# Identity built on GpSimd, packed bias rows, and chain 0's first z on VectorE behind chain 1's statistics

## The diff under test

The identity is no longer loaded but built on GpSimd by `affine_select`; a narrow copy of it is loaded later for the selector. The bias rows of all four kinds stand in 32 partitions, their rests in the next 32, in one 128x128 tile; the three GpSimd operations that prepared them are replaced by two on VectorE, placed after chain 1's z and before the second ternary weight. In the first stage chain 0's z moves from ScalarE to VectorE (and `shift` goes away), the statistics of chain 1 stand ahead of chain 0's denominator and reciprocal, both absolute sums read the turned weights, and ScalarE's `z_hi` of chain 0 stands ahead of the second absolute sum. In the last stage chain 1's means and its `sd` are done by halves, the first half's means ahead of chain 0's z. The excerpt leaves out declarations of tiles and semaphores.

```diff
@@ -38,12 +38,13 @@
 LN1S, LN1B, LN2S, LN2B, BV, B1 = (LAYERS * k for k in range(6))
 NPAR = B1 + FC * LAYERS
-ROW_K, ROW_Q, ROW_O, ROW_F = range(4)
-LO_ROW = 32
+ROW_K, ROW_Q, ROW_O, ROW_F = (LAYERS * k for k in range(4))
+BIAS_ROWS = 4 * LAYERS
+LO_ROW = BIAS_ROWS
 STATS = 6
-DEN, ALPHA, SHIFT, MS, BETA = range(5)
+DEN, ALPHA, MS, BETA = range(4)
 MEAN, VAR, MEAN_AGAIN, VAR_EPS = range(4)
 ONES_SET, BIAS_CLEARED, ALL_CONSTS, EPS_RECORDS = 1, 2, 3, 3
 SD, SD_EPS = range(2)
@@ -135,20 +136,22 @@
         m.ident = sb("ident", [P])
         m.ones = sb("ones", [SEQ])
         m.ones_r = sb("ones_r", [P], F32R)
-        m.zeros = sb("zeros", [4 * P])
+        m.zeros = sb("zeros", [1])
         m.eps = sb("eps", [1])
         m.ln_eps = sb("ln_eps", [1])
         m.minus_half = sb("minus_half", [BLK])
         m.minus_one = sb("minus_one", [1])
         m.plus_half = sb("plus_half", [BLK, 2])
         m.half_mean = sb("half_mean", [1])
-        m.sel = sb("sel", [LAYERS], F32R)
+        m.sel = sb("sel", [BIAS_ROWS], F32R)
+        m.sel_in = sb("sel_in", [2 * BIAS_ROWS])
         m.par_rows = sb("par_rows", [P])
         m.par = sb("par", [NPAR])
-        m.bias_in = sb("bias_in", [4, P])
-        m.bias = sb("bias", [4, P], F32R)
+        m.bias_in = sb("bias_in", [P])
+        m.plus_one = sb("plus_one", [1])
+        m.bias = sb("bias", [1, P], F32R)
         m.qkv = sb("qkv", [LAYERS, 3, P])
         m.w1 = sb("w1", [LAYERS, FC, P])
         m.wo = sb("wo", [LAYERS, P])
...
@@ -347,15 +349,15 @@
         sp.dma_start(m.w2[:, l, :, :], d.W2_rows[l]).then_inc(s.w2_loaded, DMA)
     load_x(0)
-    sp.dma_start(m.ident[:, :], d.ident).then_inc(s.ident_loaded, DMA)
     load_x(1)
     sp.wait_ge(s.consts, BIAS_CLEARED)
     for k, v in d.rows:
         for row in (0, LO_ROW):
-            sp.dma_start(m.bias_in[row:row + LAYERS, k, :], v).then_inc(s.bias_loaded, DMA)
+            sp.dma_start(m.bias_in[row + k:row + k + LAYERS, :], v).then_inc(s.bias_loaded, DMA)
     for base, v in d.columns:
         sp.dma_start(m.par_rows[base:base + LAYERS, :], v).then_inc(s.par_loaded, DMA)
     sp.dma_start(m.par_rows[B1:NPAR, :], d.b1.rearrange("l (c p) -> (l c) p", p=P)).then_inc(s.par_loaded, DMA)
+    sp.dma_start(m.sel_in[:, :], d.ident[:, 0:2 * BIAS_ROWS]).then_inc(s.sel_loaded, DMA)
     load_qkv(0)
     load_rest(0)
     for l in range(1, LAYERS):
@@ -397,7 +399,7 @@
     def prepare_raw(w):
         pe.wait_ge((s.up_loaded, s.down_loaded)[w], DMA)
         if w == 0:
-            pe.wait_ge(s.ident_loaded, DMA)
+            pe.wait_ge(s.ident_built, 1)
         for c in range(FC):
             last = pe.transpose(m.ps_h[1][:, (FC * w + c) * P:(FC * w + c + 1) * P], m.raw_tern[:, w, c * P:(c + 1) * P],
                                 m.ident[:, :])
@@ -421,6 +423,10 @@
+    def select(row, l, width):
+
+        return m.sel[:, row + l:row + l + 1].broadcast_to([P, width])
+
     def bias_k(l, c):
@@ -434,9 +440,9 @@
         else:
             pe.wait_ge(s.y2[c], X_STEPS[c] * l)
-        pe.matmul(m.ps_k[c][:, K_COLS], m.bias[:, ROW_K, :], m.sel[:, l:l + 1].broadcast_to([P, SEQ]), start=True, stop=False,
+        pe.matmul(m.ps_k[c][:, K_COLS], m.bias[:, 0, :], select(ROW_K, l, SEQ), start=True, stop=False,
                   skip_group_check=c == 1)
-        pe.matmul(m.ps_h[c][:, Q_COLS], m.bias[:, ROW_Q, :], m.sel[:, l:l + 1].broadcast_to([P, SEQ]), start=True, stop=False,
+        pe.matmul(m.ps_h[c][:, Q_COLS], m.bias[:, 0, :], select(ROW_Q, l, SEQ), start=True, stop=False,
                   skip_group_check=c == 1)
     def proj_qk_halves(l, c):
...
@@ -626,7 +632,6 @@
             pe.wait_ge(s.ternary, 1)
             if c == 1:
                 pe.wait_ge(s.signs, 2)
-                pe.wait_ge(s.abs_up, 1)
         else:
             pe.wait_ge(F.x_in[c], X_STEPS[c])
@@ -668,21 +673,21 @@
         last.then_inc(F.ssq[c], 1)
     ones_set()
-    keep_warm(m.ps_h[0], 1, 10)
+    keep_warm(m.ps_h[0], 1, 8)
     prepare_raw(0)
+    keep_warm(m.ps_h[0], 1, 2)
     prepare_total(0)
-    keep_warm(m.ps_h[0], 1, 2)
     prepare_raw(1)
-    keep_warm(m.ps_h[0], 1, 4)
+    keep_warm(m.ps_h[0], 1, 3)
     turn(fin, 0)
     prepare_total(1)
     keep_warm(m.ps_h[0], 1, 1)
     outer_up(fin, 0)
-    keep_warm(m.ps_k[0], 0, 2)
+    keep_warm(m.ps_k[0], 0, 1)
     turn(fin, 1)
-    prepare_par()
     keep_warm(m.ps_k[0], 0, 1)
     outer_up(fin, 1)
+    prepare_par()
     outer_down(fin, 0, 0, (0, 1, 2))
     squares_part(fin, 0, 0)
     squares_part(fin, 0, 1)
@@ -791,13 +796,9 @@
         act.dma_start(m.raw_tern[:, 1, :], d.w_down).then_inc(s.down_loaded, DMA)
     def abs_sums(w):
-        act.wait_ge((s.up_loaded, s.raw_turned)[w], (DMA, 2)[w])
-        act.activation(m.abs_terms[:, w, :], (m.raw_tern[:, 0, :], m.ps_h[1][:, FF:2 * FF])[w], ACT.Abs,
+        act.wait_ge(s.raw_turned, w + 1)
+        act.activation(m.abs_terms[:, w, :], m.ps_h[1][:, w * FF:(w + 1) * FF], ACT.Abs,
                        accum_out=m.abs_row[:, w:w + 1]).then_inc(s.abs_sums, 1)
-
-    def abs_up():
-        act.wait_ge(s.raw_turned, 1)
-        act.activation(m.abs_up[:, :], m.ps_h[1][:, 0:FF], ACT.Abs).then_inc(s.abs_up, 1)
     def signs(w):
         act.wait_ge(s.raw_turned, w + 1)
@@ -809,12 +810,6 @@
         act.wait_ge(s.consts, ALL_CONSTS)
         act.activation(m.ln_eps[:, :], m.zeros[:, 0:1], ACT.Ln, bias=m.eps[:, 0:1]).then_inc(s.ln_eps, 1)
-    def normal(F, c):
-        act.wait_ge(F.shift, 1)
-        for j in range(BLK):
-            last = act.activation(m.fz[c][:, j, :], m.x_tm[c][:, j, :], ACT.Identity, bias=m.scale[c][:, SHIFT, j:j + 1],
-                                  scale=m.scale[c][:, ALPHA, j:j + 1])
-        last.then_inc(F.z[c], 1)
     def exp_k(l, c):
         if none_at(l):
@@ -940,11 +935,9 @@
     load_raw()
     load_tables(GELU)
     abs_sums(0)
-    abs_up()
     signs(0)
-    normal(fin, 0)
+    z_hi(fin, 0)
     abs_sums(1)
-    z_hi(fin, 0)
     signs(1)
     gelu(fin, 0, 0)
     gelu(fin, 0, 1)
@@ -1007,11 +1000,9 @@
         dve.tensor_scalar(m.thr[:, w:w + 1], m.half_mean[:, :], m.ps_vo[1 - w][:, 0:1], None, ALU.mult).then_inc(s.thresholds, 1)
     def ternary(w):
-        if w == 0:
-            dve.wait_ge(s.abs_up, 1)
         dve.wait_ge(s.thresholds, w + 1)
         dve.wait_ge(s.signs, w + 1)
-        dve.scalar_tensor_tensor((m.upT, m.downT)[w][:, :, :].rearrange("p c d -> p (c d)"), (m.abs_up[:, :], m.abs_terms[:, 1, :])[w],
+        dve.scalar_tensor_tensor((m.upT, m.downT)[w][:, :, :].rearrange("p c d -> p (c d)"), m.abs_terms[:, w, :],
                                  m.thr[:, w:w + 1], m.signs[:, w, :], ALU.is_gt, ALU.mult).then_inc(s.ternary, 1)
     def keep_par():
@@ -1214,8 +1205,7 @@
         dve.wait_ge(fout.stats[c], fin.n + j + 1)
         dve.bn_aggr(m.fmv[c][:, j, MEAN:VAR + 1], m.fst[c][:, j, 0:STATS])
         last = dve.bn_aggr(m.fmv[c][:, j, MEAN_AGAIN:VAR_EPS + 1], m.fst[c][:, j, :])
-        if j == BLK - 1:
-            last.then_inc(fout.mv[c], 1)
+        last.then_inc(fout.mv[c], 1)
     def outer_stats(F, c):
         if F.first:
@@ -1239,7 +1229,7 @@
     def denominator(F, c):
         sc = m.scale[c]
-        dve.wait_ge(F.sd[c], F.n)
+        dve.wait_ge(F.sd[c], F.n if F.first or c == 0 else F.n + 1)
         dve.scalar_tensor_tensor(sc[:, DEN, :], m.sds[c][:, :, SD_EPS], EPS_RMS, m.sds[c][:, :, SD], ALU.mult,
                                  ALU.add).then_inc(F.alpha[c], 1)
@@ -1249,11 +1239,19 @@
         dve.wait_ge(F.alpha[c], 2 * F.n - 1)
         dve.reciprocal(sc[:, ALPHA, :], sc[:, DEN, :]).then_inc(F.alpha[c], 1)
-    def shift(F, c):
-        sc = m.scale[c]
-        dve.wait_ge(F.alpha[c], 2 * F.n)
-        dve.scalar_tensor_tensor(sc[:, SHIFT, :], m.fmv[c][:, :, 0], -1.0, sc[:, ALPHA, :], ALU.mult,
-                                 ALU.mult).then_inc(F.shift, 1)
+    def bias_high():
+
+        dve.wait_ge(s.bias_loaded, 8 * DMA)
+        dve.wait_ge(s.one_rows, 2)
+        dve.tensor_scalar(m.bias[:, 0, :], m.bias_in[:, :], m.plus_one[:, 0:1], None, ALU.add).then_inc(s.bias_high, 1)
+
+    def bias_low():
+
+        lo = slice(LO_ROW, LO_ROW + BIAS_ROWS)
+        dve.wait_ge(s.bias_high, 1)
+        dve.scalar_tensor_tensor(m.bias[lo, 0, :], m.bias_in[lo, :], m.plus_one[lo, 0:1], m.bias[lo, 0, :].bitcast(F32),
+                                 ALU.add, ALU.subtract).then_inc(s.bias_ready, 1)
+
     def outer_z(F, c):
         dve.wait_ge(F.alpha[c], 2 * F.n)
@@ -1327,10 +1325,10 @@
     outer_stats(fin, 0)
     outer_means(fin, 0)
+    outer_stats(fin, 1)
     denominator(fin, 0)
     alpha(fin, 0)
-    shift(fin, 0)
-    outer_stats(fin, 1)
+    outer_z(fin, 0)
     outer_means(fin, 1)
     thresholds(0)
     ternary(0)
@@ -1338,7 +1336,9 @@
     denominator(fin, 1)
     alpha(fin, 1)
     outer_z(fin, 1)
+    bias_high()
     thresholds(1)
+    bias_low()
     ternary(1)
     z_lo(fin, 1)
     square_low(fin, 0)
@@ -1425,10 +1425,10 @@
```

(64 more changed lines are left out.)

## What the kernel has to compute

```python
def ternary_linear(x, w):                  # x: tokens by d
    alpha = mean(abs(w))
    w_t = sign(w) * (abs(w) > 0.5 * alpha)
    rms = sqrt(sum(x * x, -1)) / sqrt(d)
    return (x / (rms + 1e-8)) @ w_t.T
def ffn(x):                                # w_up 512x128, w_down 128x512
    return ternary_linear(gelu_exact(ternary_linear(x, w_up)), w_down)
def layernorm(x): return (x - mean(x)) / sqrt(var(x) + 1e-5)

x = x + 0.5 * ffn(layernorm(x))            # the first stage
y = layernorm(x)
for i in range(8):                         # the eight layers
    Q, K = elu(y @ Wq[i] + bq[i]) + 1, elu(y @ Wk[i] + bk[i]) + 1
    V = y @ Wv[i] + bv[i]
    KV, Ksum = sum_tokens(K * V), sum_tokens(K)
    a = (Q * KV / (Q * Ksum + 1e-6)) @ Wo[i] + bo[i]
    y = ln(gelu(a) + y) * ln1_s[i] + ln1_b[i]
    h = gelu(gelu(y @ W1[i] + b1[i]) @ W2[i] + b2[i])
    y = ln(h + y) * ln2_s[i] + ln2_b[i]
x = x + y
x = x + 0.5 * ffn(layernorm(x))            # the last stage
```

## Where the time went without the edit

| what | value |
|---|---|
| time, median of 3 runs | 190.93 us (190.82 to 191.25) |
| time of the profiled execution | 191.66 us |
| span of the profiled core, all cores | 189.8 us, 188.3 to 189.8 us |
| granted TensorE clock of the cores | 0.995 to 1.0 |
| TensorE matmul, weight load busy | 177.1 us (93%), 156.2 us (82%) |
| VectorE busy | 140.4 us (74%) |
| ScalarE busy | 139.4 us (73%) |
| GpSimd busy | 57.3 us (30%) |

### One profiled run, no edit

One profiled execution on the slowest core, in us unless ns is written; L12 is line 12 of the kernel. 1 busy time (PEld: TensorE's weight loads), 2 busy tenths in 40 slices (PEclk: granted clock), 3 DMA queues, 4 the chain that ended last, 5 costly groups with the idle time before them and its releaser, 6 DMA issues.

```text
span 189.8 us, 3862 instructions; the slowest of 8 cores (188.3 to 189.8 us)
## 1 busy us (share of the span) xinstructions
PE 177.1 (93%) x1243; PEld 156.2 (82%) x1243; DVE 140.4 (74%) x560; ACT 139.4 (73%) x283; POOL 57.3 (30%) x126
## 2 busy tenths in 40 slices
PE   7879999999999999999999999999999999999992
PEld 7769888878887888788978897889798979898892
DVE  1498897679867885788578857985887588757873
ACT  3657388589858985898589858985898589856360
POOL 3552332233223322332223222322233223323311
PEclk9999999999999999999999999999999999999999
DMA  5266566564000000000000000000000000000002
GB/s 124 69 178 180 158 182 175 148 180 138 0 5 0 0 0 3 0 0 5 0 0 0 5 0 0 2 0 3 0 3 0 0 0 5 0 0 0 3 0 57
DMA packets 12195, 7.72 MB, mean 41 GB/s; under 512 B 1032, under 2 KB 11024, under 8 KB 12176
## 3 DMA queue, kind: packets, MB, share of 16 engines
q1 hardware_dynamic: 11504, 6.95, 13.2%
q10 hardware_dynamic: 672, 0.52, 1.3%
HBM read 7.21 MB, written 0.26 MB: 39 GB/s over the span
## 4 chain that ended last, share of the span: by engine, by line
PE 37%; DVE 15%; DMA 13%; ACT 13%; SPq 7%; issue 7%; POOL 5%; POOLq 0%; DVEq 0%; ACTq 0%
DMA w<-in_W 12%; PE ps_h L565 10%; PE ps_vo L590 7%; ACT L781 4%; PE ps_vo L601 3%; POOL rstd L1503 3%; PE ps_h L551 3%; PE ps_h L449 3%; PE ps_h L512 3%; ACT x_fm L907 2%; DVE vf L1105 2%; DVE y L1134 2%; SPq L355 2%; PE ps_h L522 2%; PE ps_k L601 2%
## 5 line engine op out<-in xcount | busy, mean ns | idle before, releaser
L781 ACT ACT_TABLE_LOAD x34 | 43.6, 1283 | 2.4 <-issue 1.8
L1503 POOL TENSOR_TENSOR rstd<-mv,minus_half 128x1 f32<-128x1 f32 x48 | 25.8, 548 | 52.5 <-DVE mv L1149 52.5
L882 ACT ACTIVATE h<-ps_h,par 128x256 f32<-128x256 f32 x64 | 26.9, 471 | 7.8 <-PE ps_h L565 3.9
L420 PE MATMUL ps_k<-ones 128*128 128x128 f32 x198 | 25.5, 277 | 0.0
L420 PEld LDWEIGHTS ps_k<-ones 128*128 128x128 f32 x198 | 23.5, 192 | 0.0
L565 PE MATMUL ps_h<-x_fm,w 128*128 128x256 f32 x96 | 23.4, 380 | 0.0
L1156 DVE TENSOR_SCALAR z<-y,mv,rstd 128x128 f32<-128x128 f32 x48 | 16.5, 344 | 4.4 <-POOL rstd L1503 3.0
L565 PEld LDWEIGHTS ps_h<-x_fm,w 128*128 128x128 f32 x96 | 17.0, 191 | 1.6
L590 PE MATMUL ps_vo<-w,h 128*128 128x128 f32 x128 | 17.1, 277 | 0.0
L590 PEld LDWEIGHTS ps_vo<-w,h 128*128 128x128 f32 x128 | 16.0, 195 | 1.3 <-issue 1.1
L1141 DVE BATCH_NORM_STATS2 st<-y 128x6 f32<-128x128 f32 x48 | 14.1, 294 | 0.8
(11 more groups left out here) (165 smaller groups left out, 433.0 us busy)
## 6 DMA issues: line engine op xcount, KB each, us to landing
w<-in_W SPq DMA_DIRECT2D x16, 256.0 KB, 3.4
qkv<-in_Wk SPq DMA_DIRECT2D x8, 64.0 KB, 3.0
qkv<-in_Wq SPq DMA_DIRECT2D x8, 64.0 KB, 2.7
qkv<-in_Wv SPq DMA_DIRECT2D x8, 64.0 KB, 2.6
wo<-in_Wo SPq DMA_DIRECT2D x8, 64.0 KB, 1.9
raw_tern<-in_w_up ACTq DMA_DIRECT2D x1, 256.0 KB, 3.5
x_tm<-in_x SPq DMA_DIRECT2D x2, 128.0 KB, 4.0
raw_tern<-in_w_down ACTq DMA_DIRECT2D x1, 256.0 KB, 5.3
```

The lines of the kernel that those rows point to most:

```text
L420: pe.matmul(ps[:, 2 * SEQ * bank:2 * SEQ * bank + P], m.ones[:, 0:P], m.ones[:, 0:P], start=True, stop=True)
L781: act.preload_act_table_set(name)
L882: act.activation(m.h[c][:, k, :], m.ps_h[c][:, k * SEQ:(k + 1) * SEQ], ACT.Gelu_apprx_tanh, bias=m.par[:, col:col + 1]).then_inc(s.gelu_h[ ...
L1503: pool.tensor_tensor(m.rstd[i][c][:, j:j + 1], m.mv[i][c][:, j, 1:2], m.minus_half[:, 0:1], ALU.pow).then_inc((s.rstd1, s.rstd2)[i][c], 1)
```

## Forecast, written ahead of the run

The prediction saw the first stage's path running through in-order ScalarE, waiting for chain 1's z: 1.48 us gained, 0.2 to 0.4 us taken back, last stage at most 0.2 us either way; 190.93 - 1.1 = 189.8 us, range 189.0 to 190.9.

## On the chip

The edit hardly moved the run time (-0.34%).

| | before | after |
|---|---|---|
| time, median of 20 runs each | 191.26 us | 190.65 us |
| ratio of after to before, 95% interval | | 0.9966 (0.9950 to 0.9981) |
| span of the profiled core, all cores | 189.8 us, 188.3 to 189.8 us | 188.8 us, 188.0 to 188.8 us |
| entry into layer 0, mean (latest) of the 8 cores | 20.18 (20.88) us | 19.78 (20.09) us |
| last residual starts, mean (latest) of the 8 cores | 185.79 (186.50) us | 185.30 (185.62) us |

The ratio is worth 0.65 us (0.36 to 0.96 us) of 191.26 us: faster, but by less than the 1.1 us forecast.

The account below looks back on a forecast made before the run.

Parts of the forecast that it names:

- the 1.1 us forecast: First stage: about 1.1 us left after the part taken back, lasting because both chains enter the layers earlier by it.
- The main cause: First stage: GpSimd's bias-row work and VectorE's z operations for chain 1 hinder each other; moving the rows restores 0.6 us.
- the first term of the sum: First stage: chain 1's two z operations on VectorE fall from 2.08 to 0.60 us, 1.48 us less on the path.
- What was taken back: First stage: ScalarE's chain 0 high part (0.38 us) ahead of the second absolute sum costs 0.2 to 0.4 us.
- The earlier x: First stage: chain 1's x at an estimated 6.5 us instead of 6.95 us, with the identity's load gone.
- the prediction's way to the slower side: Chain 1's x no earlier, chain 0's up matmuls a microsecond later, last stage delayed: 191.3 us; slower given 0.06.
- VectorE's slack: First stage: the two bias operations on VectorE fall before the second ternary weight, which has slack.
- The last stage: Chain 1's power shrinks from 1.01 to about 0.7 us, chain 0's z about 0.15 us later: at most 0.2 us either way.
- the stated range: Whole kernel time: 189.0 to 190.9 us around a predicted 189.8 us, with faster given 0.82.
- the starting number's: Whole kernel: 190.93 us, the time of the kernel before from which the prediction subtracted 1.1 us.

## Review

### Why the prediction was right in its cause and wrong in its size

**The main cause holds.** GpSimd's three operations on the bias rows held up VectorE, and taking them off GpSimd makes the gain, as the prediction had it. With that part alone on the kernel before, chain 1's z, the second ternary weight and the squares fell to 0.60, 0.75 and 0.68 us on all cores (up to 2.08, 1.65 and 1.45 us with the bias rows on GpSimd). The layers were entered 0.70 us earlier (the start of the ScalarE operation that writes chain 0's feature-major x, median of the cores), against 0.43 us for the whole change. The ratio was 0.9962 (0.9928 to 0.9995), beside 0.9966 (0.9950 to 0.9981) for the whole change. With the identity built on GpSimd alone and the bias rows left there, the ratio was 0.9987 (0.9959 to 1.0014), and every core showed such a held-up operation.

**The step that failed was the first term of the sum.** The prediction took 1.48 us off the path: 2.08 us of z on the profiled core less the 0.60 us of an undisturbed one. The runs showed 0.70 us in its place, with that part alone. The profiled core is the slowest, and there the block fell on the very operation that ScalarE waited for. On the others z took 0.67 to 1.67 us, and on six of those seven the longest block fell on the second ternary weight or the squares, which stand less directly in the way; z's mean was 1.10 us. On the profiled core, too, less than 1.48 us arrived: with that part alone chain 1's high part started 1.24 us earlier there (12.95 us before, 11.71 us), and the layers 0.98 us earlier (20.88 us before, 19.90 us).

**What was taken back came out at the top of its forecast.** The prediction let ScalarE's new order, chain 0's high part ahead of the second absolute sum, cost 0.2 to 0.4 us. Chain 0's first gelu came 0.66 us later (mean 10.40 us before, 11.06 us after), and with it chain 1's turn, which stands behind the same up matmuls on TensorE. So chain 1's high part was no earlier than before (11.68 and 11.73 us), though its z was complete 0.77 us sooner (means 11.13 and 10.36 us). With the absolute sum put first again in the changed kernel, the gelu started at 10.20 us, chain 1's high part at 10.93 us and the layers 0.39 us earlier. The cost that reached the layers was thus in the forecast range, but it came off a first term twice too large. That it would hold chain 1 through TensorE's order was not in the prediction.

**The earlier x came, but the reason given for it did not show, and it gave little.** The prediction had chain 1's x at 6.5 us because the identity's load was gone. Its statistics started at a mean of 6.22 us instead of 6.92 us in the profiled executions. With the identity's load gone and nothing else changed they started at 7.04 us, so what brings x earlier in the whole change stays open. On the profiled core they started at 6.97 us, as before (6.95 us). That x comes no earlier was the condition of the prediction's way to the slower side, in which chain 0's up matmuls start a microsecond later. Yet chain 0's z, moved to VectorE, still ended 0.3 us sooner there (8.36 us after 8.67 us), and its up matmuls started 0.61 us later (9.76 us before, 10.37 us after), behind the absolute sum. Built identity, z on VectorE and statistics ahead are together worth about 0.1 us of the entry: a median of 19.38 us with all of the change but ScalarE's new order, 19.48 us with the bias rows alone.

**VectorE's slack was there only while ScalarE was late.** The prediction put the two bias operations on VectorE (0.28 and 0.34 us) ahead of the second ternary weight, which it said has slack. After the change that holds: ScalarE goes from chain 0's squares to chain 1's gelu without a wait. It does not hold where ScalarE's order is the old one. There these operations and the ternary weight stood ahead of chain 1's low part, and ScalarE waited for chain 1's up matmuls, 0.15 to 0.28 us on the eight cores with the bias rows moved alone, and 0.30 to 0.34 us in the changed kernel with the absolute sum first. How much of this the bias operations cause, and how much the ternary weight itself, no run shows.

**The last stage stayed inside its forecast.** That was 0.2 us either way at most. From the entry into the layers to the last residual the kernel takes 165.52 us instead of 165.61 us (means). With chain 1's means and power there done whole again it takes 165.74 us, which is 0.11 to 0.13 us more than before the change (median, mean); why is open.

**The sum.** Of the first stage, 0.70 us come from the bias rows, the new order takes back 0.39 us, and the rest adds about 0.1 us. Measured are 0.40 us earlier into the layers and 0.09 us less behind them, 0.49 us on the mean core, within the 0.36 to 0.96 us that the ratio allows; on the profiled core the last residual came 0.88 us earlier. That the measured 190.65 us lies inside the stated range says little for the sum: the kernel before takes 191.26 us over 20 runs, not the 190.93 us of 3 runs from which the forecast counted down, so that of the 0.85 us above the forecast 0.33 us are the starting number's. The time is set by the slowest core of each execution, which loads can also delay: in the run with the bias rows off GpSimd one core got a weight late and entered the layers at 21.96 us, the other seven at 19.29 to 19.90 us.

### What to carry to other kernels

A wait read from the profiled core is that core's; before it goes into a sum, look at the same operation on the other cores, above all where it overlaps work of another engine by chance. Where one engine is blocked by another, count what reaches the path on each core, and then look for the wait that ends next. And when an operation moves ahead of another on an in-order engine, follow whatever stands behind the delayed one on the other engines too: here a sum of 0.6 us on ScalarE, put behind an operation that had to wait 2.19 us for its input, held both chains through TensorE's order.

### What the runs showed of the hardware

- GpSimd's operations on the bias rows and VectorE's operations on SBUF did not slow each other in proportion; one waited for the other. On core 0 of before, the ternary weight (0.75 us undisturbed) was issued at 11.25 us, during GpSimd's subtraction of 11.09 to 12.35 us, and ended at 12.90 us, 0.55 us after it. On core 3 the squares (0.68 us undisturbed) ended at 13.41 us, 0.56 us after the subtraction's end at 12.85 us. It went the other way too: on core 3 the subtraction was issued at 11.24 us, while the ternary weight ran until 11.70 us, and took 1.61 us instead of 1.25 us. The Trainium skill, "SBUF — State Buffer", section "Who interferes with whom", states that VectorE and GpSimd share a port pair under an exclusive lock, so that the one that issues second waits for the first to finish; the trace agrees for these operations.
- GpSimd's power did not hold VectorE. Before the change, the first ternary weight ran in its undisturbed 0.75 us inside a power of 1.01 us, though it is the same kind of operation as the second, which the subtraction held. On all eight cores it took 0.75 us beside the power. After the change chain 0's z of the last stage took 0.56 to 0.57 us beside a power of 0.70 us. The same section of the Trainium skill states that the pair is held for the whole instruction. These rows differ from that, and they decide here; what sets the power apart is not shown. Timeline of before, core 1:

```profile
8.02 1.01 POOL L1519 TENSOR_TENSOR sds<-fmv,plus_half 128x4 f32<-128x4 f32 x1 [2.35 <-DVE fmv L1236]
8.13 0.75 DVE L1014 SCALAR_TENSOR_TENSOR upT<-abs_up,thr,signs 128x512 fp32r<-128x512 f32 x1
```

- The low part of chain 1, one of whose two inputs is in PSUM, ran in its usual 0.41 us at 11.62 us on core 3 of before, in the middle of GpSimd's subtraction. The Trainium skill, in the same section of "SBUF — State Buffer", says that a VectorE instruction with at most one SBUF input outside the two-port modes does not contend; this row agrees.
- The subtraction that blocked most touched only 8 partitions, yet took 1.25 us even where nothing held it. A narrow operation on GpSimd was not a short one here.
- A power on GpSimd took 1.01 us on 128x4 elements and 0.69 to 0.70 us on 128x2.
